# Cross-attention normalised after its weighted sums, gates through tanh, and two q/k evictions moved to ScalarE

## The edit

The cross-attention weights stay undivided. VectorE still makes the reciprocal sums (all 16 heads at once); GpSimd spreads each over its head's eight columns, TensorE transposes that in the next step, VectorE copies it out of PSUM and multiplies the weighted sums by it as it evicts them. The sigmoid becomes 0.5 * (1 + tanh(z / 2)): ScalarE takes the tanh straight from PSUM, the ones column of v becomes 2.0, and the add and the multiplication are one instruction. ScalarE keeps the third and fourth q/k chunk pairs, the fourth between two exponentials. On VectorE the x1T copy comes before the eviction of the weighted sums, and the second row minimum after the second half of the attention. The x2T transpose goes to bank 2.

```diff
@@ gpsimd
-                    at_least(pool, xrec_done, 2 * m + 1)
+                    at_least(pool, xrec_done, m + 1)
+                    at_least(pool, xrecT_ready, m)
                     take_wait()
-                    pool.tensor_tensor(logits[:, 0:H // 2, :], logits[:, 0:H // 2, :],
-                                       xrec[:, 0:H // 2].unsqueeze(2).broadcast_to([P, H // 2, S2]),
-                                       ALU.mult).then_inc(xnorm_done[0], 1)
+                    pool.tensor_copy(xrec8[:].rearrange("p (h d) -> p h d", d=XD),
+                                     xrec[:].unsqueeze(2).broadcast_to([P, H, XD])).then_inc(xrec_spread, 1)
@@ scalar
-                    at_least(act, gates_kept, n + 1)
-                    nc.scalar.activation(gate_e[:], gate_z[:], ACT.Exp, scale=-1.0).then_inc(gate_exp_done, 1)
...
+                def keep_qk(j):
+
+                    if has(n, -2, B - 3):
+                        at_least(act, qk_ready, 4 * (n + 2) + j + 1)
+                        nc.scalar.copy((qT, kT)[u][1 - v // 2][:, 2 * j:2 * j + 2, :],
+                                       ps[:, 6, :].rearrange("p (c t) -> p c t", c=2)).then_inc(qk_b_kept, 1)
+
                 if not has(n, 0, B - 1):
                     upper_next_x()
+                keep_qk(2)
...
                         if h == 3:
                             keep_v(0)
+                        if h == 6:
+                            keep_qk(3)
...
+                if has(n, -1, B - 2):
+                    at_least(act, gates_ready, n + 2)
+                    nc.scalar.activation(gate_t[1 - u][:], ps[:, 3, 0:H], ACT.Tanh, scale=0.5).then_inc(gates_kept, 1)
                 keep_v(1)
@@ vector
-                    S.mark(dve.tensor_tensor(rgate[:], rsum[:], g, ALU.mult))
+                    S.mark(dve.scalar_tensor_tensor(rgate[:], g, 1.0, rsum[:], ALU.add, ALU.mult))
...
-                def over_xsums(half):
...
+                def over_xsums():
+
+                    heads = slice(H // 2, H)
+                    dve.wait_ge(xexp_done, 2 * m + 2)
+                    X.mark(dve.tensor_reduce(xsum[:, heads], logits[:, heads, :], AX.X, ALU.add))
+                    X.need()
+                    dve.reciprocal(xrec[:], xsum[:]).then_inc(xrec_done, 1)
...
-                if has_r:
-                    at_least(dve, xav_ready, r + 1)
-                    dve.tensor_copy(xattnT[:], ps[:, 7, 0:P]).then_inc(xattnT_kept, 1)
-
                 if has_x:
                     at_least(dve, x1T_ready, m + 1)
                     dve.tensor_copy(x1T[:], ps[:, 4, 0:P]).then_inc(x1T_kept, 1)
-                keep_qk(2)
+
+                if has_r:
+                    at_least(dve, xrecT_ready, r + 1)
+                    dve.tensor_copy(xrecT[:], ps[:, 4, P:2 * P]).then_inc(xrecT_kept, 1)
+                    dve.wait_ge(xrecT_kept, r + 1)
+                    at_least(dve, xav_ready, r + 1)
+                    dve.tensor_tensor(xattnT[:], ps[:, 7, 0:P], xrecT[:], ALU.mult).then_inc(xattnT_kept, 1)
...
-                if has_s:
-                    at_least(dve, gate_exp_done, n + 1)
-                    S.mark(dve.tensor_scalar(gate_1[:], gate_e[:], 1.0, None, ALU.add))
...
-                if has_s:
-                    S.need()
-                    S.mark(dve.reciprocal(gate[:], gate_1[:]))
...
                     masked(3)
-                    minimum(1)
 
                 if has_s:
                     over_sums(1)
                     with_gates(1)
                     normalise(1)
 
+                if has_x:
+                    minimum(1)
...
-                    dve.tensor_copy(x2T[:], ps[:, 4, 0:P]).then_inc(x2T_kept, 1)
-                if has_x:
-                    over_xsums(0)
-                keep_qk(3)
+                    dve.tensor_copy(x2T[:], ps[:, 2, 0:P]).then_inc(x2T_kept, 1)
...
-                if has_v:
-                    at_least(dve, gates_ready, n + 2)
-                    dve.tensor_copy(gate_z[:], ps[:, 3, 0:H]).then_inc(gates_kept, 1)
...
-                    over_xsums(1)
+                    over_xsums()
@@ tensor
                 def transpose_probs(half, b):
-                    at_least(pe, xnorm_done[half], b + 1)
+                    at_least(pe, xexp_done, 2 * b + half + 1)
...
+                if has_r:
+                    at_least(pe, xpT_b_kept, 2 * r + 1)
+                    at_least(pe, xrec_spread, r + 1)
+                    tr(ps[:, 4, P:2 * P], xrec8[:], ident[:]).then_inc(xrecT_ready, 1)
...
                     at_least(pe, x2_done, r + 1)
-                    at_least(pe, xpT_b_kept, 2 * (r + 1))
                     if has_x:
-                        at_least(pe, xscores_kept, 4 * m + 3)
-                    tr(ps[:, 4, 0:P], row[u][:, 0:P], ident[:]).then_inc(x2T_ready, 1)
+                        at_least(pe, xscores_kept, 4 * m + 1)
+                    tr(ps[:, 2, 0:P], row[u][:, 0:P], ident[:]).then_inc(x2T_ready, 1)
```

More of the change, by code:

```diff
@@ L152, in decoder_layer @@
         probs = [sb(f"probs{g}", [P, 4, P]) for g in range(4)]
-        gate_z, gate_e, gate_1, gate = (sb(f"gate_{s}", [P, H]) for s in ("z", "e", "1", "g"))
+        gate_t = [sb(f"gate_t{u}", [P, H]) for u in range(2)]
         rsum = sb("rsum", [P, 2, 4])
@@ L173, in decoder_layer @@
         xrec = sb("xrec", [P, H])
+        xrec8 = sb("xrec8", [P, P])
+        xrecT = sb("xrecT", [P, P])
         xprobsT = sb("xprobsT", [S2, H, P])
@@ L235, in decoder_layer @@
             sem("w_hi_done"), sem("w_lo_done"), sem("x_hi_done"), sem("x_lo_done"))
-        qk_ready, v_ready, qk_kept, v_kept = sem("qk_ready"), sem("v_ready"), sem("qk_kept"), sem("v_kept")
+        qk_ready, v_ready, v_kept = sem("qk_ready"), sem("v_ready"), sem("v_kept")
+        qk_kept, qk_b_kept = sem("qk_kept"), sem("qk_b_kept")
         scores_ready, tanh_done, exp_done, causal_done = (
@@ L242, in decoder_layer @@
         y_ready, y_kept = sem("y_ready"), sem("y_kept")
-        gates_ready, gates_kept, gate_exp_done = sem("gates_ready"), sem("gates_kept"), sem("gate_exp_done")
+        gates_ready, gates_kept = sem("gates_ready"), sem("gates_kept")
         stats_done = [sem(f"stats{k}_done") for k in (1, 2)]
@@ L250, in decoder_layer @@
         lowest_done, shifted, xexp_done = sem("lowest_done"), sem("shifted"), sem("xexp_done")
-        xrec_done, xnorm_done = sem("xrec_done"), [sem(f"xnorm_done{k}") for k in range(2)]
+        xrec_done, xrec_spread = sem("xrec_done"), sem("xrec_spread")
+        xrecT_ready, xrecT_kept = sem("xrecT_ready"), sem("xrecT_kept")
         xpT_ready, xpT_kept, xpT_b_kept = sem("xpT_ready"), sem("xpT_kept"), sem("xpT_b_kept")
@@ L386, in _ @@
             for u in range(2):
-                const(pool.memset(v1[u][:, :, DH:HEAD_W], 1.0))
+                const(pool.memset(v1[u][:, :, DH:HEAD_W], 2.0))
                 const(pool.memset(row[u][:], 0.0))
@@ L605, in _ @@
         def _(dve):
-            S, X, R = Chain(dve, dve_s, 7), Chain(dve, dve_x, 2), Chain(dve, dve_r, 10)
+            S, X, R = Chain(dve, dve_s, 5), Chain(dve, dve_x, 2), Chain(dve, dve_r, 10)
             T = Chain(dve, dve_t, 5 + 11)
@@ L622, in keep_qk @@
                         at_least(dve, qk_ready, 4 * (n + 2) + j + 1)
-                        bank, dst = (2, 3, 6, 6)[j], (qT, kT)[u][1 - v // 2]
+                        dst = (qT, kT)[u][1 - v // 2]
                         dve.tensor_copy(dst[:, 2 * j:2 * j + 2, :],
-                                        ps[:, bank, :].rearrange("p (c t) -> p c t", c=2)).then_inc(qk_kept, 1)
+                                        ps[:, 2 + j, :].rearrange("p (c t) -> p c t", c=2)).then_inc(qk_kept, 1)
                 av_out = ps[:, 0:2, 0:4 * HEAD_W].rearrange("p g (k d) -> p g k d", d=HEAD_W)
@@ L634, in with_gates @@
                 def with_gates(half):
-                    g = gate[:, 8 * half:8 * half + 8].rearrange("p (k g) -> p g k", g=2)
+                    g = gate_t[u][:, 8 * half:8 * half + 8].rearrange("p (k g) -> p g k", g=2)
+                    dve.wait_ge(gates_kept, n + 1)
                     S.need()
-                    S.mark(dve.tensor_tensor(rgate[:], rsum[:], g, ALU.mult))
+                    S.mark(dve.scalar_tensor_tensor(rgate[:], g, 1.0, rsum[:], ALU.add, ALU.mult))
                 def normalise(half):
@@ L951, in scores @@
                     if g == 0:
-                        at_least(pe, qk_kept, 4 * min(n + 2, B) if isinstance(n, int) else 4 * (n + 2))
+                        at_least(pe, qk_kept, 2 * min(n + 2, B))
+                        at_least(pe, qk_b_kept, 2 * min(n + 2, B))
                         at_least(pe, attnT_kept, 2 * n)
@@ L985, in project_qk @@
                         if isinstance(n, int) and n < 3:
-                            at_least(pe, qk_kept, 4 * (n + 2))
+                            at_least(pe, qk_kept, 2 * (n + 2))
                         at_least(pe, xpT_kept, 2 * (n - 2) + 1)
@@ L992, in project_qk @@
```

(10 more changed lines are left out.)

## The program it belongs to

```python
# gated causal self-attention, 16 heads of 64
q, k, v = split(x @ w_qkv);  sim = 50 * tanh(q * 64**-0.5 @ k.T / 50)
out = softmax(causal(sim)) @ v * sigmoid(x @ w_gates)
x = layernorm(x + out @ w_out)
# cross-attention to 77 context rows, 16 heads of 8
logits = (x @ wq + bq) @ (ctx @ wk + bk).T / sqrt(8) + mask * -1e9
x = layernorm(x + softmax(logits) @ (ctx @ wv + bv) @ wo + bo)
# router, one expert of eight for each token
p, e = max_and_argmax(softmax(x @ Wr))
x = layernorm(x + p * (gelu(x @ W1[e] + b1[e]) @ W2[e] + b2[e]))
```

## Where the time went without the edit

| | |
|---|---|
| time, median of 3 runs | 811.09 us (810.07 to 811.35) |
| profiled execution, its own time | 809.32 us |
| span of its profile | 807.6 us |
| mean granted TensorE clock | 0.964 |
| TensorE matmul busy | 722.1 us (89%) |
| TensorE weight load busy | 635.0 us (79%) |
| VectorE busy | 645.8 us (80%) |
| ScalarE busy | 416.0 us (52%) |
| GpSimd busy | 288.1 us (36%) |
| chain that ended last, by engine | VectorE 47%, TensorE 18%, ScalarE 13%, issue 12%, GpSimd 7% |

### Profiler output for the unedited kernel

How to read it: one execution, slowest core, us unless ns; L and a number is a source line. 1 busy time by engine, 2 the same in 40 slices (tenths; PEclk the granted TensorE clock), 3 DMA queues, 4 the chain that set the end, 5 groups by cost and what they waited for, 6 DMA issues and landing times.

```text
span 807.6 us, 20065 instructions
## 1 busy us (share of the span) xinstructions
PE 722.1 (89%) x6801; PEld 635.0 (79%) x6801; DVE 645.8 (80%) x2020; ACT 416.0 (52%) x1270; POOL 288.1 (36%) x459
## 2 busy tenths in 40 slices
PE   4999899999999999999999999999999885389994
PEld 4888788888888888888888888888888773289993
DVE  4478888888888888888888888888888776537773
ACT  2465555555555555555555555555555552045551
POOL 2132333333333333333333333333333332127775
PEclk9999999999999999999999999999999996579998
DMA  8100000000000000000000000000000000267760
GB/s 227 33 8 16 11 16 11 15 8 18 9 17 9 17 9 17 10 17 9 17 11 17 10 17 10 17 10 13 15 9 11 13 5 5 67 171 192 192 189 16
DMA packets 34522, 29.99 MB, mean 37 GB/s; under 512 B 9593, under 2 KB 27881, under 8 KB 34424
## 3 DMA queue, kind: packets, MB, share of 16 engines
q1 hardware_dynamic: 26360, 13.96, 6.7%
q10 hardware_dynamic: 5760, 10.49, 4.5%
q0 software_dynamic: 2304, 4.27, 1.6%
HBM read 23.28 MB, written 5.93 MB: 36 GB/s over the span
## 4 chain that ended last, share of the span: by engine, by line
DVE 47%; PE 18%; ACT 13%; issue 12%; POOL 7%; DMA 1%; POOLq 0%; SPq 0%; ACTq 0%; DVEq 0%
ACT logits L549 11%; DVE logits L666 5%; PE ps L1182 5%; PE ps L1172 5%; DVE kT L624 4%; POOL rstd L425 4%; DVE lowest L657 3%; DVE logits L649 3%; DVE qT L624 3%; DVE logits L679 3%; DVE xsum L674 3%; POOL var_eps L422 2%; PE ps L998 2%; ACT v L537 2%; DVE gate L717 2%
## 5 line engine op out<-in xcount | busy, mean ns | idle before, releaser
L549 ACT ACTIVATE logits<-logits,lowest 128x77 f32<-128x77 f32 x256 | 88.6, 349 | 198.6 <-DVE lowest L657 198.6
L1028 PEld LDWEIGHTS ps<-v,probs 128*128 128x128 f32 x1024 | 121.6, 192 | 5.2 <-DVE attn L642 1.9
L1028 PE MATMUL ps<-v,probs 128*128 128x65 f32 x1024 | 121.7, 272 | 1.2 <-DVE attn L642 1.0
L444 POOL TENSOR_TENSOR logits<-logits,xrec 128x616 f32<-128x616 f32 x32 | 39.3, 1229 | 184.8 <-DVE xrec L676 184.8
L506 ACT ACTIVATE probs<-ps 128x512 f32<-128x512 f32 x128 | 69.5, 595 | 52.6 <-PE ps L961 52.4
L453 POOL DMA_INDIRECT scratch<-row,pos_i x32 | 35.1, 1098 | 166.8 <-DVE row L813 161.4
L998 PE MATMUL ps<-x_hi,w_hi 128*128 128x256 f32 x256 | 81.4, 318 | 10.2 <-DVE w_lo L854 7.9
L361 POOL TENSOR_SCALAR_AFFINE_SELECT probs<-probs 128x512 f32<-128x512 f32 x128 | 79.8, 655 | 23.4 <-ACT probs L512 23.4
L1047 PE MATMUL ps<-ident,logits 128*77 128x128 f32 x512 | 71.0, 283 | 9.6 <-DVE placed L801 6.2
L961 PE MATMUL ps<-qT,kT 64*128 64x128 f32 x1024 | 74.4, 285 | 0.7 <-DVE placed L867 0.5
L512 ACT ACTIVATE probs<-probs 128x512 f32<-128x512 f32 x128 | 73.7, 632 | 0.0
(11 more groups left out here) (158 smaller groups left out, 1683.4 us busy)
## 6 DMA issues: line engine op xcount, KB each, us to landing
w<-in_W ACTq DMA_DIRECT2D x40, 256.0 KB, 2.8
trow<-scratch SPq DMA_DIRECT2D x40, 66.0 KB, 2.2
xT_sb<-in_xT SPq DMA_DIRECT2D x16, 128.0 KB, 2.2
x_sb<-in_x SPq DMA_DIRECT2D x32, 64.0 KB, 1.9
w_sb<-in_W SPq DMA_DIRECT2D x4, 512.0 KB, 6.1
wqkv_sb<-in_w_qkv SPq DMA_DIRECT2D x3, 512.0 KB, 5.0
ctx_sb<-in_ctxT SPq DMA_DIRECT2D x32, 38.5 KB, 1.8
scratch<-nobody_row SPq DMA_DIRECT2D x8, 132.0 KB, 1.7
```

The lines of the kernel that those rows point to most:

```text
L549: last = nc.scalar.activation(logits[:, h, :], logits[:, h, :], ACT.Exp, bias=lowest[:, h:h + 1], scale=-1.0, accum_out=xsum[:, h:h + 1])
L1028: last = mm(ps[:, w, k * HEAD_W:(k + 1) * HEAD_W], probs[g][:, k, :], v1[u][:, head_of(g, k), :], start=True, stop=True)
```

## A guess before measuring

The first stage was taken to set the time, its chain running nearly throughout on VectorE. A gain of 0.8 us in each of 32 steps, about 26 us, gave 785 us, between 760 and 802.

## Timing with the edit

Run time went down by 1.7%.

The changed kernel takes 796.63 us (median of 4 runs, 796.31 to 797.5) against 810.58 us before (4 runs, 809.75 to 811.35). The ratio is 0.9833, with a 95% interval of 0.9819 to 0.9847: 14 us faster.

A forecast was written before the change was run, and what follows sets the result against it.

The forecast's parts named there:

- VectorE loses some 3.7 us a step: VectorE, each step: copies, gate work, half the weights' division and shift time go, one copy comes; mostly turning into waits.
- the gate's add: VectorE's add in making the gate, dropped from each step: counted as 0.61 us less work.
- The shift: VectorE's subtraction at the time of GpSimd's division: falls from 1.54 to about 0.8 us.
- The first minima: First half of a step: weighted sums evicted later, TensorE's next projections wait behind them; minima perhaps 0.4 us later.
- ScalarE's additions: Fourth q/k copy (about 0.56 us) and tanh on ScalarE: second half's sums stay put; lengthening the chain by 0.8 means slower.
- The division behind the sums: VectorE's division on the way to the row reciprocal: its removal is the gain left, 0.80 us a step.
- From the reciprocal that completes the token rows to the next x: End of a step, up to the next first layer norm rows: 3.0 us pass as before.
- TensorE allows little more than 2 us: TensorE's work fills about 18.4 us of a step with the new transpose, limiting any gain to little more than 2 us.

## Afterwards

### Why the prediction held, and which term was too large

The main cause of the gain is that the cross-attention weights are no longer divided. Done alone on the kernel before, this part took 791.15 us against 810.89, a step of 19.82 in place of 20.50 us: more than the 14 us that the whole change won. The main cause that the whole change won no more is the fourth q/k copy. On ScalarE it stands between the exponentials and the copies of the transposed attention, for which TensorE waits. Back on VectorE, with all else as changed, the kernel took 781.81 in place of 796.63 us.

The direction and the range were right: 785 us was forecast, 760 to 802, and 796.63 measured. The gain was 14 us where 26 were forecast. Point by point, in a step that begins with x, where VectorE writes the rows of the first layer norm:

- **VectorE loses some 3.7 us a step, most of which turns into waits.** Right in kind, too large in size. VectorE's busy time fell by 90 us, 2.8 us a step, and the time by 14 us; the chain that ended last went from 47% VectorE to 51% TensorE. The terms that the prediction lists, with the trace's 0.24 us for the gate's reciprocal, add up to 3.4 us, and the gate's add, entered as 0.61 us, was mostly a wait already: with the new normalisation alone the same add took 0.16 us.
- **The shift, VectorE's subtraction of the second eight heads' row minima, falls from 1.54 to about 0.8 us without GpSimd's division beside it.** Right: 0.79. With GpSimd's division left out and nothing else changed, the shift took 0.79 us, and the kernel 791.21 us in place of 810.62. By the Trainium skill, page "SBUF — State Buffer", section "Who interferes with whom", a VectorE instruction with two SBUF inputs contends with a GpSimd instruction that reads SBUF, and the ports that the two engines share are an exclusive lock; the trace of the kernel before agrees, since in 31 steps the shift began 0.07 to 0.91 us behind such a division and ended 0.65 to 0.66 us behind its end, whatever its start.
- **The first minima, and so the first exponential, come perhaps 0.4 us later.** The size was nearly right, 0.57 us; the reason given, that the weighted sums are evicted later, was a part of it. With that eviction put first the kernel gained 4.1 us, and the stretch from x to the first exponential fell by 0.16 us. The larger part, 0.43 us, is read from the timelines and was not tested alone: TensorE begins the weighted sums 0.27 us behind x, where before it began them 0.16 us ahead, because VectorE now reaches x while TensorE is still at the work of the step before.
- **ScalarE's additions make up for what the shift gives, so VectorE's sums of the second eight heads' exponentials stand where they stood.** Right: from x to them 14.45 us before and 14.57 after (8.05 + 3.35 + 3.05 and 8.62 + 3.71 + 2.24). The copy costs 0.47 us in the exponentials' stretch, as its return to VectorE showed, and the shift's stretch gives 0.81.
- **The division behind the sums, 0.80 us, is the gain.** This is the term that was too large: the stretch from the sums to the reciprocal that completes the token rows fell by 0.38 us, from 2.76 to 2.38. The new place for waiting was overlooked. Behind the sums VectorE needs the place product (each token's row among those of its expert), which TensorE computes behind the output projection and a set of transposes, 3.83 us after ScalarE begins the attention copies in the kernel before and 3.41 us after in the changed one. Before, VectorE came for it 4.83 us after that start, when it was long done. Now its sums begin 2.24 us after that start in place of 3.05, because the shift is short, the division is gone, and VectorE waits 0.30 us. The shift's 0.81 us and the division's 0.80 thus run into the same wait, and together 1.19 us came through. It is not the fourth copy: with that copy back on VectorE the product still came 3.41 us behind the start of the attention copies, and the wait stayed at 0.30 us. With VectorE's division alone left out of the kernel before, where the shift stays slow, the same stretch fell by 0.78 us and the kernel to 789.3 us. So the division was worth its 0.80 us only where the sums had not already come earlier.
- **From the reciprocal that completes the token rows to the next x 3.0 us pass as before.** Right: 3.16 and 3.17.
- **TensorE allows little more than 2 us.** Not reached. Five kernels with quite different edits had mean steps of 19.73 to 19.82 us, 0.7 to 0.8 below the start. Leaving out GpSimd's division and leaving out VectorE's gained 0.7 us a step each, and both together, by normalising in the eviction, gained 0.7 too: there the shift gave 0.84 us and the division, for the wait behind the sums, 0.34, while the longer way from x to the first exponential took 0.57. What holds at 19.7 us is not one engine by itself: with the fourth copy back, the chain is 51% TensorE, 19% VectorE and 16% ScalarE. Which of its links would have to go next was not tried.

The rest is at the ends. The changed kernel without the fourth copy's move spans 781.7 us, and the kernel before with the new normalisation alone 791.8: of these 10.1 us some 2.4 lie in the 29 ordinary steps, 4.7 in the last two steps, 2.7 before the first x and 0.4 behind the last. Gates, the third copy and the new order thus matter little in an ordinary step. They were not told apart, and the start says little: two kernels that are alike up to the first x reach it 2.0 us apart.

### What to carry to other kernels

An engine that is only 52% busy can still be the one that others wait for: before work moves to it, look at what stands next in its order and who waits for that. One 0.58 us copy on ScalarE, ahead of a copy that TensorE waited for, cost 14.8 us, while on busier VectorE it disappeared in a wait. And when an instruction is slower than another of its size, look at what runs beside it: taking GpSimd's share of the work away gave VectorE as much as taking VectorE's own. Two savings on the way to the same wait do not add up; price them together.

### What was not expected of the hardware

That the 128x616 shift, which nothing edits, would fall from 1538 to 790 ns without GpSimd's division beside it was forecast; it stayed at 1535 ns when only VectorE's division was left out. Not expected was that it does not slow down but waits, and that it was not the only one. The gate's add, 128x16, took 0.62 us at 431.16 us in the kernel before and ended 0.03 us behind the instruction of GpSimd's causal masking that ran beside it; in the kernel with the new normalisation alone, where it starts as such an instruction ends, it took 0.16 us. The same 128x512 copy out of PSUM takes 577 ns on ScalarE and 683 on VectorE in the changed kernel, so the slower engine for the copy was the better place for it.
